# Another order of GpSimd's first two tiles, and twelve identity matmuls ahead of TensorE's first work

## The diff under test

TensorE, once GpSimd has made the identity and ScalarE the first squares, multiplies the identity by itself 12 times into a bank that it uses later. GpSimd waits for VectorE's last remainders of the first tile (`kvl_ok`) before it forms the second tile's kv, where it waited for the first tile's kv (`kv_ok`). In the first turn it makes the second tile's remainders before it forms the third tile's kv instead of after.

```diff
+WARM = 12
...
         def _(pe):
             pe.wait_ge(setup_pool, 2)
+            pe.wait_ge(square_first, 1)
+            for _ in range(WARM):
+                pe.matmul(ps_t[:, 0:P], ident[:], ident[:], start=True, stop=True)
...
             for part in prod:
                 pool.memset(part[:], 0.0).then_inc(setup_pool, 1)
-            pool.wait_ge(kv_ok, 2)
+            pool.wait_ge(kvl_ok, 1)
             form(pool, At(1))
 
             def turn(t):
+                if t.within(0, 1):
+                    split_kv(t + 1)
                 if not t.within(TILES - 2, TILES):
                     form(pool, t + 2)
-                if t.within(0, 1):
-                    split_kv(t + 1)
                 split_shared(t)
                 if not t.within(0, 1) and not t.within(TILES - 1, TILES):
                     split_kv(t + 1)
```

## The computation

```python
kv = jnp.einsum('bhil,bhjl->bijhl', k_, v_)          # k = v = ctx: products of pairs of rows
y = jnp.fft.irfft(jnp.fft.rfft(kv, n=2*L) * jnp.fft.rfft(ssm_kernel, n=2*L), n=2*L)[..., :L]
out = jnp.einsum('bijhl,bhil->bjhl', y + kv * D[None, None, None, :, None], q_)
...
x = x + jnp.tanh(g_xattn[0]) * attn(ctx, ctx, _layernorm(x))
x = x + jnp.tanh(g_ffn[0]) * moe(_layernorm(x))      # 16 experts, the best 2 of each row, and 2 shared
```

## Where the time went without the edit

| what | before |
|---|---|
| median of 3 runs | 740.82 us (733.64 to 741.54) |
| the profiled execution, its own time | 740.17 us |
| its span | 738.4 us |
| TensorE (PE) busy | 716.7 us, 97% |
| VectorE (DVE) busy | 569.2 us, 77% |
| ScalarE (ACT) busy | 460.0 us, 62% |
| GpSimd (POOL) busy | 374.3 us, 51% |
| granted TensorE clock, mean | 0.997 |

### Its profile

One profiled execution on the slowest core, in us unless ns is written; L12 is line 12 of the kernel. 1 busy time (PEld: TensorE's weight loads), 2 busy tenths in 40 slices (PEclk: granted clock), 3 DMA queues, 4 the chain that ended last, 5 costly groups with the idle time before them and its releaser, 6 DMA issues.

```text
span 738.4 us, 15553 instructions
## 1 busy us (share of the span) xinstructions
PE 716.7 (97%) x4602; PEld 676.2 (92%) x4602; DVE 569.2 (77%) x1111; ACT 460.0 (62%) x659; POOL 374.3 (51%) x190
## 2 busy tenths in 40 slices
PE   3999999999999999999999989999999999999998
PEld 3999999999998999899999988998999999999997
DVE  7899999999965578428899487949996799679942
ACT  7575757575432222126888676848896789578931
POOL 5999888887401065042443553436445534544320
PEclk9999999999999999999999999999999999999999
DMA  7778787867522122563576577757576674342101
GB/s 238 233 227 278 218 275 214 280 216 255 186 82 64 29 44 29 154 188 86 162 210 202 116 221 215 211 164 169 128 216 175 164 208 95 64 72 47 29 2 57
DMA packets 48404, 114.88 MB, mean 156 GB/s; under 512 B 7472, under 2 KB 8624, under 8 KB 48336
## 3 DMA queue, kind: packets, MB, share of 16 engines
q1 hardware_dynamic: 35792, 89.67, 37.1%
q0 software_dynamic: 12544, 24.40, 17.6%
HBM read 157.78 MB, written 29.26 MB: 253 GB/s over the span
## 4 chain that ended last, share of the span: by engine, by line
PE 62%; DMA 16%; DVE 11%; issue 6%; ACT 2%; POOL 1%; ACTq 0%; DVEq 0%; SPq 0%; POOLq 0%
PE pair L1304 16%; DMA out<-ys,slot_info 14%; PE bank L1304 13%; PE pair L1329 10%; PE pair L1235 8%; PE bank L1329 5%; PE bank L1186 4%; PE pair L1312 3%; PE bank L1246 2%; DVE prod L830 2%; DVE bank L835 2%; DVE x L801 2%; DVE rows L842 1%; DVE st L781 1%; DVE bank L838 1%
## 5 line engine op out<-in xcount | busy, mean ns | idle before, releaser
L1151 DVE TENSOR_TENSOR w_lo<-raw,w_hi 128x1408 fp32r<-128x1408 f32 x94 | 148.6, 1622 | 42.5 <-ACT w_hi L734 42.4
L1442 POOL DMA_INDIRECT out<-ys,slot_info x47 | 89.7, 1908 | 158.7 <-DMA out<-ys,slot_info 79.3
L734 ACT ACTIVATE w_hi<-raw 128x1408 fp32r x94 | 124.9, 1374 | 5.8 <-issue 3.5
L1429 POOL DMA_INDIRECT tn<-t_rows,slot_info x47 | 75.0, 1596 | 70.9 <-DVE tT_lo L889 38.0
L1235 PE MATMUL pair<-kv_hi,toep_hi 128*128 128x288 f32 x320 | 100.6, 314 | 1.3 <-DMA toep_lo<-kpad_lo 1.2
L1235 PE MATMUL pair<-kv_lo,toep_hi 128*128 128x288 f32 x320 | 95.3, 298 | 0.0
L1235 PE MATMUL pair<-kv_hi,toep_lo 128*128 128x288 f32 x320 | 95.2, 297 | 0.0
L1156 DVE TENSOR_TENSOR w_lo<-raw,w_hi 128x1536 fp32r<-128x1536 f32 x47 | 82.4, 1753 | 6.5 <-ACT w_hi L741 6.5
L1380 POOL TENSOR_TENSOR kv_lo<-kv,kv_hi 128x2304 fp32r<-128x2304 f32 x15 | 77.4, 5157 | 6.0 <-ACT kv_hi L626 6.0
L741 ACT ACTIVATE w_hi<-raw 128x1536 fp32r x47 | 69.2, 1473 | 2.0 <-DMA raw<-in_weights 1.7
L830 DVE TENSOR_TENSOR prod<-pair,q 128x256 f32<-128x256 f32 x128 | 53.6, 419 | 14.9 <-PE pair L1235 9.5
(11 more groups left out here) (223 smaller groups left out, 2012.0 us busy)
## 6 DMA issues: line engine op xcount, KB each, us to landing
raw<-in_weights SPq DMA_DIRECT2D x94, 704.0 KB
raw<-in_weights SPq DMA_DIRECT2D x47, 768.0 KB
toep_hi<-kpad_hi SPq DMA_DIRECT2D x15, 512.0 KB, 4.5
toep_lo<-kpad_lo SPq DMA_DIRECT2D x15, 512.0 KB, 6.2
cx<-in_ctx SPq DMA_DIRECT2D x15, 384.0 KB, 6.3
stage<-in_weights SPq DMA_DIRECT2D x16, 272.0 KB, 6.7
xt<-in_x SPq DMA_DIRECT2D x16, 256.0 KB, 6.3
xr<-in_x SPq DMA_DIRECT2D x16, 256.0 KB, 6.7
```

Source lines behind the costliest of these rows:

```text
L734: act.activation(w_hi[s % 2][:, a:b], raw[:, bass.ds(half + a, b - a)], ACT.Copy).then_inc(hi_ok[n_], 1)
L1151: dve.tensor_tensor(w_lo[s % 2][:, a:b], raw[:, bass.ds(half + a, b - a)], w_hi[s % 2][:, a:b].bitcast(F32), ALU.subtract).then_inc(lo_ok[ ...
L1429: pool.indirect_dma_start(out=tn[o % 3][:], out_offset=None, in_=t_rows, in_offset=bass.IndirectOffsetOnAxis(ap=slot_info[:, 3 * i:3 * i + ...
L1442: pool.indirect_dma_start(out=out, out_offset=bass.IndirectOffsetOnAxis(ap=rows, axis=0), in_=ys[o % 3][:], in_offset=None, bounds_check=R ...
```

## Expected

The prediction took TensorE to set the first phase's pace from the second tile on, with GpSimd nearly as loaded at the first tiles. It summed 740.8 + 3.0 = 743.8 us and predicted 743.5 us, range 737 to 748.

## On the chip

The kernel now needs 0.57% more time.

The changed kernel took 741.59 us (median of 20 runs, 737.8 to 745.92) against 739.11 us before (20 runs, 733.34 to 742.59). The ratio of the two is 1.0057, with a 95% interval of 1.0032 to 1.0083: 0.0057 x 739.11 = 4.2 us slower, by the interval 2.4 to 6.1 us. All ratios leave out runs that are more than 1.5% above the fastest of their kernel, while the medians count every run.

A forecast was written before the change was run, and what follows sets the result against it.

The forecast's parts named there:

- TensorE sets the pace after the first tiles and gives nothing back: First phase, from the second tile: TensorE's blocks of eight transposes stand 12.15 us apart, so lost time is not regained.
- The other way that the prediction allowed for: First tiles: TensorE's early start counts and an unseen slack hides GpSimd's later round, giving 739.6 us; no separate chance given.
- VectorE's remainders take 5.12 us beside GpSimd, and would end near 12.5 alone: First tile: VectorE's two remainder pieces, without GpSimd's product beside them, end near 12.5 us instead of 14.42.
- The identity products are worth at most some 1.5 us before the second tile: TensorE before the second tile: 12 products may bring the doubled matmul rate forward, worth at most some 1.5 us.
- Second tile's remainders at 24.1, 1.2 us earlier: GpSimd, second tile: kv formed from 12.5 us, copied by ScalarE until about 18.9, remainders until 24.1 instead of 25.25.
- The next remainders 16.05 us later, at 40.1; TensorE ready near 36, waits some 4 us, and only once: Third tile: GpSimd's remainders end at 40.1 us instead of 37.15; TensorE waits some 4 us, once.
- The third tile's convolution 3.0 us later, and that is the sum: TensorE, third tile: convolution starts 3.0 us later, and this alone is added to the 740.8 us of before.
- 743.5 us, within 1%: Whole kernel: 743.5 us, range 737 to 748; chance 0.87 of a time within 1% of before.

## Review

### Why the prediction was right

The change costs 2.48 us by the medians (739.11 to 741.59 us), 4.2 us by the ratio of the runs (1.0057, interval 2.4 to 6.1 us), and 4.10 us in the profiles, at the matmuls that make the routing table at the start of the second phase. The main cause is the order of GpSimd's work in the first turn. The third tile's kv, which GpSimd used to form while it could not yet make the second tile's remainders, now comes after them and delays the third tile's remainders from 37.15 to 40.06 us. TensorE waits 3.68 us for them and then runs at half its clock for about 3 us. With the new order alone the routing table starts 3.68 us later than in the kernel before; with the whole change 4.10; with the whole change but the old order 1.10, at a ratio of 0.9988 (0.9956 to 1.0021).

Point by point:

- *TensorE sets the pace after the first tiles and gives nothing back.* Right. The delay is 4.03 us at the transposes of the third tile and 4.10 us at the routing table, 250 us later. The other way that the prediction allowed for, a slack that hides GpSimd's later round, did not occur.
- *VectorE's remainders take 5.12 us beside GpSimd, and would end near 12.5 alone.* Right in the time: they ended at 12.44. But the prediction took both pieces for pieces of 576. The second has 1152 elements; alone they took 0.76 and 1.36 us, with 1.02 us of waiting for ScalarE between them. The earlier end gained nothing by itself, since the next block waited for the Toeplitz rows until 13.81.
- *The identity products are worth at most some 1.5 us before the second tile.* About right for TensorE's own pace: it was through with the first tile at 23.30 us instead of 25.27, 1.97 us earlier, of which 0.31 came with the transfer. Of this it waited 0.88 us away. With the identity products alone the second tile's convolution could start no earlier than 24.99, as the old remainders ended at 24.89; so the early rate needs the earlier remainders to be worth anything.
- *Second tile's remainders at 24.1, 1.2 us earlier.* Right: 24.08 us, and the convolution started 1.18 us earlier.
- *The next remainders 16.05 us later, at 40.1; TensorE ready near 36, waits some 4 us, and only once.* Right in place and size: 40.06 us, TensorE done at 36.48, idle for 3.68 us, and no idle time of over 0.4 us after it up to 200 us. With one piece of 1.37 us taken out of GpSimd's queue ahead of these remainders the wait shrank to 2.43 us.
- *The third tile's convolution 3.0 us later, and that is the sum.* The start was 2.74 us later. But the step that makes the sum from it failed, as it left a term out: what the wait does to the clock. The granted clock fell to 0.57 in 40 to 44 us and the tile took 12.10 us instead of 10.81. That is 1.29 us more, and with it the shift is 4.03 us and not 3.0. With the wait filled by identity products the clock was 1.00 and the tile took 10.80 us.
- *743.5 us, within 1%.* The measured 741.59 lies in the range, and the change is within 1%. That it came out below 743.5 is the base: the sum started from a median of three runs, 740.8, where twenty runs give 739.11, 1.7 us less. The cost of 3.0 us lies between the 2.48 us of the medians and the 4.2 us of the ratio, and inside the interval of the ratio, so the timed runs do not show the missing term; the profiles do. That the number was so close is partly luck.

What stays open is what the late start and the identity products do by themselves. The three parts, each measured alone, sum to 3.68 + 1.27 - 0.34 = 4.61 us at the routing table, where the whole change has 4.10, but the last two terms are not theirs. With the late start alone the 1.27 us came with a transfer that landed 0.61 us later and with a clock that rose later; with the identity products alone the 0.34 us came with another transfer, after which GpSimd went on 0.33 us earlier. With the late start and the products together, in the old order, the table came 1.10 us later, behind a wait of 1.05 us for the second tile's remainders. Every one of these figures is from one execution.

### What to carry to other kernels

When a helper engine works ahead of the engine that sets the pace, look at what its queue does in the time in which it would have to wait: work that fills such a gap is free. Moved behind the waiting work it costs its length, less the time by which the waiting work now comes earlier: here 4.15 - 1.17 = 2.98 us, and the next remainders were 2.91 us late. It is worth nothing to have one tile's input a microsecond earlier if the same queue then delivers the next tile's 3 us late. And a wait of TensorE is to be charged with what follows it: here 3.68 us of idle time cost another 1.29 us at the lower clock, which identity products in the gap avoided.

### What the runs showed of the hardware

Around the third tile the clock fell behind 3.68 us of TensorE's idle time (0.57 in 40 to 44 us) and behind 2.90 us (0.63 in the same stretch), but not behind 2.43 us (1.00). The next observation shows that this is no safe limit.

The identity products held the full rate over the wait for the first tile's Toeplitz rows, near 12 to 14 us, in some runs only. Up to that point these kernels are the same for TensorE. The matmuls ran on 0.13 us apart behind idle times of 1.65 us (identity products alone), 1.87 us (the whole change) and 1.94 us (one piece of GpSimd's work put later). They ran on 0.24 us apart behind 1.93 us (the change with the old order) and 2.11 us (the whole change with its later wait filled by products), and the windows of the last one show it:

```profile
14.00:16.00 2.00, 1.37 (x6) 0.67 1.05 412
16.00:18.00 2.00, 2.00 (x10) 0.50 1.06 389
```

So the 12 products are no sure way to the full rate, and the length of the idle time alone does not tell whether the rate falls: 1.94 us kept it and 1.93 us lost it.

The column of the granted clock has to be read with the matmuls' spacing: in the kernel before it says 1.00 for 12 to 20 us, although the matmuls at 15 us start 0.24 us apart, and with the late start alone it says 1.00 for 18 to 20 us, where they do so too. In both traces it had shown no change of level up to then.

VectorE and GpSimd held each other up, as single lines of their timelines show. The first three are from the kernel before, where they work at the same time, the others from the changed kernel, where they do not:

```profile
9.30 3.32 DVE L846 TENSOR_TENSOR kv_lo<-kv,kv_hi 128x576 fp32r<-128x576 f32 x1 [0.16 <-ACT kv_hi L636]
11.96 1.25 POOL L376 TENSOR_TENSOR kv<-cx 128x256 f32<-128x256 f32 x1
12.55 1.88 DVE L846 TENSOR_TENSOR kv_lo<-kv,kv_hi 128x1152 fp32r<-128x1152 f32 x1
```

```profile
9.30 0.76 DVE L848 TENSOR_TENSOR kv_lo<-kv,kv_hi 128x576 fp32r<-128x576 f32 x1 [0.16 <-ACT kv_hi L638]
11.08 1.36 DVE L848 TENSOR_TENSOR kv_lo<-kv,kv_hi 128x1152 fp32r<-128x1152 f32 x1 [1.02 <-ACT kv_hi L638]
```

GpSimd's large product, which had started first at 8.53 us, took 3.47 us with VectorE beside it and 3.48 without. Its small one took 1.25 us and 0.73. So both paid, each for what the other had started before: VectorE's first piece ended at 12.62, 0.62 us after the large product (12.00), and the small product at 13.21, 0.59 us after that piece. The Trainium skill, "SBUF — State Buffer", in "SBUF: two separate sides", describes the port pair of the two, for operations such as these, as an exclusive lock that the first to start keeps for its whole instruction; the trace of the kernel before agrees with that.
